# Expert layers on four tiles at a time in a graph network and mixture-of-experts kernel

**Profile.** How to read it: one execution, slowest core, us unless ns; L and a number is a source line. 1 busy time by engine, 2 the same in 40 slices (tenths; PEclk the granted TensorE clock), 3 DMA queues, 4 the chain that set the end, 5 groups by cost and what they waited for, 6 DMA issues and landing times.

```text
span 3327.1 us, 48692 instructions
## 1 busy us (share of the span) xinstructions
PE 1492.9 (45%) x10346; PEld 1353.8 (41%) x10346; DVE 2203.1 (66%) x5787; ACT 1405.0 (42%) x3635; POOL 1734.3 (52%) x1738
## 2 busy tenths in 40 slices
PE   5111111222222222222200000088599999999999
PEld 4111111122222111111100000077599999999999
DVE  6555555655555577777755555499577777777776
ACT  3233333333333355555533333233755555555554
POOL 6577777777777777777777777676100000000000
PEclk9555555555555555555555555599799999999999
DMA  7666666666666666666666666533200000000000
GB/s 211 176 216 216 216 216 216 216 217 216 217 219 218 216 210 217 216 218 220 219 209 204 204 206 211 170 63 50 76 8 7 6 9 6 6 6 6 9 6 9
DMA packets 176570, 479.08 MB, mean 144 GB/s; under 512 B 41816, under 2 KB 99256, under 8 KB 151432
## 3 DMA queue, kind: packets, MB, share of 16 engines
q1 hardware_dynamic: 112312, 358.07, 28.4%
q0 software_dynamic: 60720, 119.54, 15.5%
q10 hardware_dynamic: 3488, 0.86, 0.1%
HBM read 153.71 MB, written 324.64 MB: 144 GB/s over the span
## 4 chain that ended last, share of the span: by engine, by line
PE 31%; DMA 21%; POOL 18%; issue 13%; DVE 9%; ACT 6%; DVEq 1%; POOLq 0%; ACTq 0%; SPq 0%
DMA R<-scratch_table,iw 20%; PE bank L1053 17%; POOL R L560 17%; PE bank L1070 8%; ACT R L654 3%; DVE R L1329 3%; PE bank L1007 3%; DVE AUX L1464 3%; DVE R L1332 2%; POOL R L540 1%; PE bank L1079 1%; PE bank L1093 1%; ACT L654 1%; ACT AUX L688 1%; DVEq L1329 1%
## 5 line engine op out<-in xcount | busy, mean ns | idle before, releaser
L560 POOL DMA_INDIRECT R<-scratch_table,iw x1568 | 1542.6, 984 | 477.9 <-issue 373.0
L654 ACT ACTIVATE R<-R 128x128 f32<-128x128 f32 x1568 | 594.5, 398 | 1201.2 <-DMA R<-scratch_table,iw 1193.6
L1329 DVE SCALAR_TENSOR_TENSOR R<-R,AUX 128x128 f32<-128x128 f32 x1568 | 546.8, 349 | 772.0 <-ACT R L654 758.0
L1332 DVE SCALAR_TENSOR_TENSOR R<-R,AUX 128x256 f32<-128x256 f32 x1568 | 750.5, 479 | 0.0
L781 ACT ACTIVATE TB<-bank,bnb,bns 128x256 f32<-128x256 f32 (+1 forms) x800 | 401.5, 555 | 390.3 <-PE bank L1053 383.0
L908 PE MATMUL bank<-AUX 128*128 128x128 f32 (+1 forms) x784 | 235.2, 475 | 649.6 <-DVE CB L1347 401.9
L908 PEld LDWEIGHTS bank<-AUX 128*128 128x128 f32 x784 | 190.8, 329 | 700.0 <-issue 446.2
L1564 DVE CAST TB_rounded<-TB 128x512 fp32r<-128x512 f32 (+1 forms) x400 | 167.3, 418 | 222.8 <-ACT TB L781 222.1
L1053 PE MATMUL bank<-TB_rounded,R_rounded 128*128 128x256 f32 (+1 forms) x1600 | 292.6, 285 | 2.5 <-issue 2.5
L1053 PE MATMUL bank<-CB_rounded,R_rounded 128*128 128x256 f32 (+1 forms) x1600 | 287.7, 282 | 3.2 <-ACT TB L781 2.7
L1070 PE MATMUL bank<-R_rounded,TB_rounded 128*128 128x256 f32 x1568 | 286.2, 284 | 1.1 <-DVE TB L1583 1.1
(11 more groups left out here) (276 smaller groups left out, 2495.0 us busy)
## 6 DMA issues: line engine op xcount, KB each, us to landing
scratch_sums<-R SPq DMA_DIRECT2D x196, 1024.0 KB
scratch_maxes<-R SPq DMA_DIRECT2D x196, 512.0 KB
R<-scratch_table,iw POOLq DMA_INDIRECT x1568, 2.7
AUX<-scratch_xt SPq DMA_DIRECT2D x147, 128.0 KB, 2.4
scratch_xt<-AUX SPq DMA_DIRECT2D x49, 128.0 KB
X<-in_x SPq DMA_DIRECT2D x3, 2048.0 KB, 15.7
out_y<-TB SPq DMA_DIRECT2D x24, 256.0 KB, 2.1
AUX<-in_L_ffn_W SPq DMA_DIRECT2D x4, 1024.0 KB, 9.1
```

Source lines behind the costliest of these rows:

```text
L560: pool.indirect_dma_start(out=ring[:, u, 0:RW], out_offset=None, in_=tbl[:, :], in_offset=bass.IndirectOffsetOnAxis(ap=iw[:, u:u + 1], axi ...
L654: act.activation(ring[:, u, RW:RW + BF], ring[:, u, 0:BF], ACT.Copy, scale=ring[:, u, BF:BF + 1]).then_inc(row_weighted, 1)
L1329: v.scalar_tensor_tensor(out=stm[:, u, :], in0=stm[:, pv, :], scalar=neg[:, bass.ds(w * U + u, 1)], in1=ring[:, u, 0:BF], op0=ALU.add, op1 ...
L1332: v.scalar_tensor_tensor(out=sts[:, u, :].rearrange("p (a b) -> p a b", a=2), in0=sts[:, pv, :].rearrange("p (a b) -> p a b", a=2), scalar ...
```

**Timings so far.**

- time, median of 3 runs: 3326.4 us (3326.22 to 3340.94)
- the profiled execution's own time: 3328.9 us
- its span: 3327.1 us
- mean granted clock of TensorE over the span: 0.683
- PE busy / DVE busy / ACT busy / POOL busy: 1492.9 / 2203.1 / 1405.0 / 1734.3 us
- slices of the span (of 40) in which PE is 90% busy or more: the last 11

**Task.**

```
x = x + gnn(layernorm(x), edges) + mix(layernorm(x))
x = x + ffn(layernorm(x))

def ffn(x, Wr, br, W1, b1, ..., W2, b2, ..., Wo, bo):
    w = softmax(x @ Wr + br)                       # 8 router weights per node
    h = einsum('bfd,edh->bfeh', x, W1) + b1
    h = relu(bn(h, g1, be1, m1, v1))
    h = einsum('bfeh,ehk->bfek', h, W2) + b2
    h = relu(bn(h, g2, be2, m2, v2))
    y = einsum('bfeh,ehd->bfed', h, Wo) + bo
    return einsum('bfed,fe->bfd', y, w)
```

**Modification.** Groups of the expert stage now have four tiles (512 nodes), but for the first one and the last two, which have three: 13 groups. A layer-1 or layer-2 matmul streams 512 columns, or 384, and fills its bank; layer 3 is as before, with two tiles to a bank. The hidden parts have one buffer for each layer in place of two, and `split` waits for their last reader, where `evac` did. Sums are made in X itself, and stored from there. The router's matmuls take upper and lower weights side by side, four in place of six for each tile, and are issued one tile at a time between the layers. The product of router weights and biases, a float32 matmul with 8 rows before, has its three parts stacked on 72 rows of the rounded type. The transposes of the next group's layer norm go to banks 6 and 7, in two halves, before and after layer 3 of expert 4.

```diff
-GT = 2
+GT = 4
 GN = GT * P
-GROUPS = NT // GT
+GROUPS = 12
+EDGE = (NT - (GROUPS - 2) * GT) // 3 * P
+assert 3 * (EDGE // P) + (GROUPS - 2) * GT == NT
 ROUNDS = EX + 1
-
-
-
+HALF = GT // 2
 L_START = 4
-L3_START = 3 * GT
-ACC_START = 2 * GT
+L3_START = 4
+ACC_START = 4
+
+
+def tile0(g):
+    if isinstance(g, int) and g == 0:
+        return 0
+    if isinstance(g, int) and g == GROUPS:
+        return NT - EDGE // P
+    return g * GT + (EDGE // P - GT)
+
+
+def halves(w):
+    return [(p, p * HALF, min(HALF, w // P - p * HALF)) for p in range(2)]
...
-        HB = 2 * 2 * KD * GN
-        hid = [TBH[:, l * HB:(l + 1) * HB].rearrange("p (b q f) -> p b q f", b=2, q=2) for l in range(2)]
+        HB = 2 * KD * GN
+        hid = [TBH[:, l * HB:(l + 1) * HB].rearrange("p (q f) -> p q f", q=2) for l in range(2)]
...
-        acc = TB[:, o:o + 2 * GT * D].rearrange("p (b s n) -> p b s n", b=2, s=GT)
...
+        BK = 2 * 32 + EX
+        wT, bo3 = TABSH[0:BK, 0:GN], TABSH[0:BK, GN:GN + D]
...
                 act.wait_ge(hidden_lower_made[l], q + 1)
-                if l == 0:
-                    act.wait_ge(layer2_made, q * 2 + (L_START - 2))
-                else:
-
-                    act.wait_ge(layer3_made, g * (ROUNDS * GT) + e * GT + (GT if e >= 2 else 0) + L3_START - 2 * GT)
                 for m in range(KD):
...
+            def front_turn(G, p, w=GN):
+                _, s0, n = halves(w)[p]
...
-                ng = w // P
-                h2 = hid[1][:, e % 2, :, :]
-                for s in range(ng):
-
-                    pe.wait_ge(expert_added, g * (ROUNDS * GT) + ((e - 1 if e else -2) * GT + s + 1 + ACC_START))
-                    for wp, xp in PARTS:
+                for p, s0, n in halves(w):
+
+                    pe.wait_ge(expert_added, g * (2 * ROUNDS) + ((e - 1 if e else -2) * 2 + p + 1 + ACC_START))
+                    for s in range(s0, s0 + n):
+                        for wp, xp in PARTS:
+                            for k in range(KD):
+                                mm = pe.matmul(bank[4 + p][:, (s - s0) * D:(s - s0 + 1) * D], hid[1][:, xp, k * w + s * P:k * w + (s + 1) * P], EWP[2][wp][:, e, k, :],
+                                               start=(wp == 0 and xp == 0 and k == 0), stop=(xp == 1 and k == KD - 1))
+                    mm.then_inc(layer3_made, 1)
+
+            def router(g, gb, w, tiles):
+                for s in tiles:
+                    for xp in range(2):
                         for k in range(KD):
-                            mm = pe.matmul(bank[4 + s][:, 0:D], h2[:, xp, k * w + s * P:k * w + (s + 1) * P], EWP[2][wp][:, e, k, :],
-                                           start=(wp == 0 and xp == 0 and k == 0), stop=(xp == 1 and k == KD - 1))
-                    mm.then_inc(layer3_made, 1 if ng == GT else GT)
-
-            def router(g, gb, w):
-                pe.wait_ge(router_copied, g + 1)
-                for s in range(w // P):
-                    for wp, xp in PARTS:
-                        for k in range(KD):
-                            mm = pe.matmul(bank[7][:, s * EX:(s + 1) * EX], xg[:, gb, xp, k * w + s * P:k * w + (s + 1) * P], wrp[:, wp, k, :],
-                                           start=(wp == 0 and xp == 0 and k == 0), stop=(xp == 1 and k == KD - 1))
-                mm.then_inc(logits_made, 1)
-
-            def weights_out(g, gb, w):
+                            to = bank[7][:, s * 2 * EX:(s + 1) * 2 * EX].rearrange("p (q e) -> p q e", q=2)
+                            mm = pe.matmul(to[:, 0:2 - xp, :], xg[:, gb, xp, k * w + s * P:k * w + (s + 1) * P], wrp[:, 0:2 - xp, k, :],
+                                           start=(xp == 0 and k == 0), stop=(xp == 1 and k == KD - 1))
+                    if s == w // P - 1:
+                        mm.then_inc(logits_made, 1)
...
-            def bias_round(g, w):
-                pe.wait_ge(router_copied, g + 2)
-                ng = w // P
-                for s in range(ng):
-                    pe.matmul(bank[6][:, s * D:(s + 1) * D], wT[:, s * P:(s + 1) * P], bo[:, :],
-                              start=True, stop=True).then_inc(layer3_made, 1 if ng == GT else GT)
+            def bias_round(g, w, more=True):
+                if isinstance(g, int) and g == 0:
+                    pe.wait_ge(weights_lower_made[2], 2)
+                pe.wait_ge(router_parts_made, g * 2 + 4)
+                if more:
+                    pe.wait_ge(logits_shifted, g + 2)
+                for p, s0, n in halves(w):
+                    for s in range(n):
+                        mm = pe.matmul(bank[6 + p][:, s * D:(s + 1) * D], wT[:, (s0 + s) * P:(s0 + s + 1) * P], bo3, start=True, stop=True)
+                    mm.then_inc(layer3_made, 1)
...
             def group(g, gb, w, w_before, w_next):
                 for e in range(EX):
...
                         first(g + 1, 1 - gb, w_next)
                     if e == 1 and w_before:
                         bias_round(g - 1, w_before)
+                    if e == 0:
+                        router(g, gb, w, range(1 if not w_before else 3, w // P))
                     layer(1, g, e, gb, w)
+                    if e == EX - 1 and w_next:
+                        router(g + 1, 1 - gb, w_next, range(1, 2))
                     if e == 0 and w_before:
                         layer3(g - 1, EX - 1, w_before)
                     if e == 2:
-                        weights_out(g, gb, w)
+                        weights_out(g, gb, w, w_before)
                     if e == 5 and w_next:
-                        front_turn(g + 1, w_next)
+                        front_turn(g + 1, 0, w_next)
                     if e > 0:
                         layer3(g, e - 1, w)
+                    if e == 5 and w_next:
+                        front_turn(g + 1, 1, w_next)
+                    if e == EX - 1 and w_next:
+                        router(g + 1, 1 - gb, w_next, range(2, 3))
...
+            def router_lower(g, w):
+                v.wait_ge(router_parts_made, g * 2 + 3)
+                v.tensor_tensor(wT[32:32 + EX, 0:w], bank[7][0:EX, 0:w], as_f32(wT[0:EX, 0:w]), ALU.subtract).then_inc(router_parts_made, 1)
...
             def split(l, g, e, w):
 
+                if l == 0:
+                    v.wait_ge(layer2_made, g * (2 * EX) + (2 * e + L_START))
+                else:
+                    v.wait_ge(layer3_made, g * (2 * ROUNDS) + ((e - 1 if e else -2) * 2 + 2 + L3_START))
                 v.wait_ge((layer1_copied, layer2_copied)[l], g * (2 * EX) + (2 * e + 2 + KD))
-                v.tensor_copy(hid[l][:, e % 2, 0, 0:KD * w], hf[:, l, 0:KD * w]).then_inc(hidden_upper_made[l], 1)
+                v.sem_inc(waits_carried, 1)
+                v.tensor_copy(hid[l][:, 0, 0:KD * w], hf[:, l, 0:KD * w]).then_inc(hidden_upper_made[l], 1)
                 v.wait_ge(hidden_upper_made[l], g * EX + (e + 1))
-                v.tensor_tensor(hid[l][:, e % 2, 1, 0:KD * w], hf[:, l, 0:KD * w], as_f32(hid[l][:, e % 2, 0, 0:KD * w]),
+                v.tensor_tensor(hid[l][:, 1, 0:KD * w], hf[:, l, 0:KD * w], as_f32(hid[l][:, 0, 0:KD * w]),
                                 ALU.subtract).then_inc(hidden_lower_made[l], 1)
 
-            def add_tile(g, gb, e, s, ng):
-                if s >= ng:
-                    return
-                r = g * (ROUNDS * GT) + (e * GT + s)
-                inc = 1 if ng == GT else GT
-
-                v.wait_ge(layer3_made, r + inc + L3_START + (GT - 1 - s if e == EX and ng == GT else 0))
-                out, ps = acc[:, gb, s, :], bank[4 + s][:, 0:D] if e < EX else bank[6][:, s * D:(s + 1) * D]
-                v.wait_ge(expert_added, r + (1 - GT + ACC_START))
-                if e == 0:
-                    x1 = X3[:, bass.ds(g * GT + s, 1), :].rearrange("p a f -> p (a f)")
-                    v.scalar_tensor_tensor(out=out, in0=ps, scalar=wsm[:, gb, s, 0:1], in1=x1,
-                                           op0=ALU.mult, op1=ALU.add).then_inc(expert_added, inc)
-                elif e < EX:
-                    v.scalar_tensor_tensor(out=out, in0=ps, scalar=wsm[:, gb, s, e:e + 1], in1=out,
-                                           op0=ALU.mult, op1=ALU.add).then_inc(expert_added, inc)
-                else:
-                    v.tensor_tensor(out, out, ps, ALU.add).then_inc(expert_added, inc)
-
-            def group(g, gb, w, w_before, w_next, prev_stores):
-                ng = w // P
+            def add_half(g, gb, e, p, w):
+                _, s0, n = halves(w)[p]
+                r = g * (2 * ROUNDS) + (e * 2 + p)
+                v.wait_ge(layer3_made, r + (1 + L3_START))
+                v.wait_ge(expert_added, r + (ACC_START - 1))
+                v.sem_inc(waits_carried, 1)
+                for s in range(n):
+                    x1 = X3[:, bass.ds(tile0(g) + (s0 + s), 1), :].rearrange("p a f -> p (a f)")
+                    if e < EX:
```

(141 more changed lines are left out.)

119 lines of the change are left out of this document (65 added, 54 removed).

**After the run.** The kernel now needs 1.5% less time.

The kernel after takes 3281.5 us, median of 4 runs (3277.9 to 3281.7), against 3326.3 before: ratio 0.985, 95% interval 0.983 to 0.988. That is 44.8 us less; 73 were forecast, and the time lies only 0.5 us inside the upper end of the range. The two profiled executions are further apart than the medians: the spans are 3327.1 and 3276.1 us, 51.0 apart. All of the difference is in the expert stage. Its first layer-1 matmul starts at 2383.95 us before and 2384.06 us after, so the stage shrank from 943.2 to 892.0 us.

A forecast was written before the change was run, and what follows sets the result against it. TensorE was taken to bound the expert stage. Ten groups gaining 60 us, three-tile groups 12 and the last tile 8 made 80; less 4 for drain and fill and 3 for stalls, net 73: 3253 us, range 3232 to 3282.

The forecast's parts named there:

- the sign: Whole kernel: faster by over 0.5% was given 0.94, within 0.5% 0.03, slower 0.03.
- The bound: Expert stage: TensorE busy for all 600 of 600 us at full granted clock, so its pitch sets the time.
- Wide matmuls: Layers 1 and 2: 192 matmuls of 512 columns per four tiles save 17 to 18 ns each, 3.4 us.
- the other 12 ns: Layers 1 and 2: some 12 ns paid per matmul beside 107 ns of streaming, once instead of twice at 512 columns.
- Router: Router matmuls per four tiles: from two times 1.26 us to 16 of some 105 ns, saving 0.8 us.
- bias product, 1.8: Router weights times biases, per four tiles: from two times 1.13 us to four matmuls of 118 ns, saving 1.8 us.
- Three groups of three tiles: Three-tile groups of the expert stage: about 4 us won each, 12 us together.
- The lone last tile: Single last tile before: about 27 us for its short matmuls where its share is 18.7, so 8 us won.
- Edges, fill and drain: Ends of the stage: 12 us from three-tile groups and 8 from the last tile, against 4 for longer drain and fill.
- Stalls from single buffers: Expert stage: single hidden buffers with more small waits may stall TensorE some tenths per group, about 3 us lost.
- The rival: Expert steps: TensorE waits about 1 us at some 100 for VectorE's split, near 3350 us; given little, slower 0.03.

**Why the prediction had the sign and overstated the gain.**

**What made the kernel faster.** TensorE was the bound of the expert stage and stayed it, so matmul time that was taken out came off the end. The stage became 51.1 us shorter in the traces: ten groups of four tiles gained 40.6 us, the groups at the two ends of the node list 13.9 (in place of a lone last tile there are three groups of three), and stops at new passes of TensorE's loop took back 3.4. Of the 4.06 us that each group of four tiles gained (74.94 us for two groups of two before, 70.88 after), the gaps in the timelines give the product of router weights and biases about 2.0 us and the router 0.9; the other 1.2 are put down to the wide matmuls. The short matmuls are the larger part. Undone one at a time, the old bias product (float32, 8 rows) costs 1.6 us per group of four (3297.5 us against 3281.5), six router matmuls in place of four 0.9 (3293.0), and the wide matmuls cut in halves 0.7 (3288.0). Undone together they cost 3.24 us per group, so they explain 3.2 of the 4.06. The time is then 3326.1 us, against 3324.5 for the kernel before on the same chip; some 11 us of that are longer stops at new passes of the loop, so that the two times agree is in part chance.

**The bound.** Right. TensorE was busy for 600 of 600 us in a stretch of the stage before, and for 396.9 of 400 after, at full granted clock in both.

**Wide matmuls, forecast 3.4 us per group, measured 0.7 to 1.2.** This is the term that was mis-sized. With the wide matmuls cut in halves alone the group took 0.7 us more; 192 matmuls at the pitches below give 1.0; 1.2 is what the other parts leave of the group's gain. It is most of the miss: at least 2.2 us in each of ten groups, 22 us of the 28 by which 44.8 falls short of 73. That the time still lay in the range, by 0.5 us, is owed to the range's width and not to this term.

I divided 256 columns by 2.4 GHz, got 107 ns, and called the other 12 ns of the 118 a cost per matmul that a wider one pays only once. From the start of one matmul to the next the traces have 118.5 ns at 256 columns, 175.0 at 384 and 231.7 at 512. These pitches lie on a line: 0.442 ns for a column and 5.3 ns for a matmul. So most of the 12 ns was paid per column, and a wide matmul pays it again.

Blocks of bare matmuls, with all other engines idle, show that the type matters. In bfloat16, 256 and 512 columns take 109.1 and 215.8 ns, 0.417 ns a column and 2.4 ns a matmul; in the rounded 32-bit type of this kernel 512 take 233.6 ns, at the same granted clock. The Trainium skill, page "TensorE: Matmul & The Clock Gate", section "Back-to-back issue gap", gives N / 2.4 + 2.5 ns at full clock for a single matmul by itself, and about 131 ns at 512 columns for a sustained stream of loads and matmuls. The bfloat16 blocks are such a stream and still agree with the first (215.8 ns at 512 columns), not with the second. The rounded type agrees with neither (231.7 ns), and the measurement decides.

The trace before could not show the slope, but it held a warning. The last group's 128-column matmuls took 110 ns, and I read that as support for a fixed cost. At 128 columns something else sets the pace: 5.3 + 128 x 0.442 is only 62 ns, and the router's matmuls of 8 columns also take about 105 ns (1.26 us for twelve). A line through 128 and 256 columns therefore says nothing of the slope above.

**Router, forecast 0.8 us per group, and bias product, 1.8.** Right in mechanism and size: 0.9 and 2.0 by the timelines, 0.9 and 1.6 with each undone alone. Two rounds of the bias product delayed the layers around them by 2.5 us before: the gap between two layers was 1.15 us for each round, and the first matmuls behind it were 0.1 us late. One round of four takes 0.52. Issuing the router matmuls one tile at a time, between the layers, is worth nothing. With all 16 in one block behind the first layer the pitch was the same 70.88 us and the time 3278.8 us.

**Three groups of three tiles, forecast 4 us each.** A plain one takes 54.03 us, where three tiles took 1.5 x 37.47 = 56.2 before: 2.2 us each. Here too the wide matmuls give little: 192 x (1.5 x 118.5 - 175.0) ns, or 0.5 us. The lone last tile was worth what I said: 8 experts of 3.39 us, 27 us for a share of 18.7. Edges, fill and drain together gave 13.9 us (51.1 less 37.2, the ten groups' gain without the 3.4 us of the stops), where I had 16.

**Stalls from single buffers, forecast 3 us.** The rival, that TensorE would wait about 1 us at each of some 100 expert steps, did not come. TensorE waited for another engine only at the start of the stage (mainly 3.1 us for ScalarE, 2.7 before) and at the drain of the last group (mainly 2.67 us for VectorE). But 3.4 us went another way that I had not seen. TensorE's loop over two groups holds 832 matmuls after and some 620 before, and at each of the two new passes in the trace the group is 1.7 us longer, with idle time of 1.56 and 1.55 us that the profile puts down to no wait. Before, no pass showed any. The size of the stop does not simply follow the number of matmuls: it was 1.5 to 2.0 us in every run with 832 to 1,216 of them in the loop, and 4.9 and 4.2 us with all three parts undone, some 1,240. The 1,216 belong to the kernel with its wide matmuls cut in halves; this is the first of its two stops:

```profile
2737.40 0.50 PE L1074 MATMUL bank<-CB_rounded,R_rounded 128*128 128x256 f32 x2 [1.89 <-issue]
```

Nor does the cost end with the stop. With six router matmuls for a tile, each stop was followed by some 3.4 us at half clock, and the group was 3.4 us longer and not 1.7. With the loop unchanged and only bare matmuls added behind the last group, this came at one of the two passes: 3.7 us longer, and 1.7 at the other. With all three parts undone the two passes cost 14.2 us together.

The queues that bring instructions point to the cause. From 2500 to 3200 us, some nine passes of its loop, the kernel before has only the stores in its DMA queues, and the kernel after has this:

```profile
q1 hardware_dynamic: 5280, 5.24, 2.2%
q8 instruction: 38, 0.62, 0.3%
q14 instruction: 21, 0.17, 0.1%
```

Part of that belongs to groups written out ahead of the loop and behind it, where TensorE does not stand. But one pass of the loop, from 2732 to 2875 us, also brings 8 packets of q8 (0.13 MB), so by the queues the larger loop is fetched anew in a pass, and the smaller one is not. The Trainium skill, page "Runtime: NRT & Kernel Launch", section "Instruction fetch mechanics", says that TensorE's instruction memory holds 2,048 instructions, in blocks of 256, and that a taken branch stalls for a fetch when its target is not in the current window of two blocks. The traces agree in direction only. The loop of before, some 1,240 matmuls and loads and 156 waits by its source, is longer than two blocks and does not stall; the loop after, 1,664 and 162 waits, is below 2,048 by this count and does. No run changed the loop alone, so that the fetch is the cause is argued and not shown, and what sets the size of the stop is open.

**The sum again, from the traces.** Ten groups gained 4.06 us each, the passes of the loop cost 3.4 in all, and the edges gave the remaining 13.9: 51.1 us of the stage. The medians differ by 44.8. The profiled execution of before lies 2.6 us above its median and that of after 3.7 below, and this scatter makes the other 6.3 us.

**What to carry to other kernels.**

Where TensorE is full, count what short matmuls hold it, before you make the long ones longer: here a float32 product with 8 rows and a few router matmuls of 8 columns were worth more than making 192 matmuls of 512 columns out of 384 of 256. Split the time from one matmul to the next into a cost per matmul and a cost per column from two widths at which the stream sets the pace, in the type that the kernel uses, and not from a nominal clock. When a loop body grows, look at the instruction queue and at idle time with no releaser where the loop starts again.

**What the runs showed of the hardware.**

- The rounded 32-bit type streams at 0.442 ns a column at full granted clock, bfloat16 at 0.417. At half clock the rounded type shows no surcharge over one column a cycle; bfloat16 was not run there. In the start of the stage, where the clock is at 1.2 GHz, 384 columns of the rounded type took 0.64 us for two, 320 ns each, which is one column a cycle (timeline of the kernel after):

```profile
2396.19 0.84 PE L1073 MATMUL bank<-TB_rounded,AUX_rounded 128*128 128x384 f32 x2
2396.83 0.84 PE L1073 MATMUL bank<-TB_rounded,R_rounded 128*128 128x384 f32 x2
```

- What holds the rounded type back is open. It is not the other engines' work and not the number of rows: 512 columns took 233.6 ns with the other engines idle, and 233.2 with 64 rows as well.
- Matmuls of 8 or 16 columns with new weights in the rounded type cost 90 to 106 ns each: 0.36 us for four set singly, 0.59 for six, 1.70 for sixteen in a block.
- Two stops of 4.9 and 4.2 us in all at a new pass of the loop brought the clock to half, for some 5 and 3 us behind the stop, and the groups grew by 7.8 and 6.4 us, more than the idle time. After stops of 1.5 to 2.0 us, without a change in the loop, the clock fell at some passes and not at others.
